# One-hots of a graph network's weighted edge stages: made on ScalarE instead of VectorE

**Profile.** The page is one execution under the profiler, slowest core; times in us unless marked ns, Lnnn a source line. Parts: engine busy times, 40 slices in busy tenths (PEclk is TensorE's granted clock), DMA queues, the critical chain, the costliest instruction groups (busy, mean ns, idle before and its releaser), DMA issues. The chain is left out here.

```text
span 8836.3 us, 145087 instructions
## 1 busy us (share of the span) xinstructions
PE 6334.6 (72%) x30117; PEld 4108.4 (46%) x30118; DVE 6572.0 (74%) x17527; ACT 2800.8 (32%) x8101; POOL 5221.3 (59%) x5097
## 2 busy tenths in 40 slices
PE   2799677775687875787875777876566665777775
PEld 2344455554454543555552333433445553554554
DVE  9679878786677765777766878787577665888887
ACT  1789100002565643555532433333011011000000
POOL 0000677771677774766654666665577774766664
PEclk6899777777899997999988988888777776766665
DMA  2000455553344443433345767666455555544554
GB/s 71 0 0 0 110 131 131 131 131 72 103 116 115 111 111 88 129 113 112 114 111 156 197 180 192 187 190 146 104 144 142 145 144 92 132 118 120 125 125 96
DMA packets 709587, 1045.70 MB, mean 118 GB/s; under 512 B 293740, under 2 KB 509804, under 8 KB 708844
## 3 DMA queue, kind: packets, MB, share of 16 engines
q0 software_dynamic: 272384, 792.16, 35.2%
q1 hardware_dynamic: 436460, 245.33, 11.2%
HBM read 968.81 MB, written 68.16 MB: 117 GB/s over the span
## 5 line engine op out<-in xcount | busy, mean ns | idle before, releaser
L940 POOL DMA_INDIRECT rows<-table,slots x5088 | 5219.0, 1026 | 2532.6 <-issue 1459.0
L1029 PE MATMUL ps_sum<-rows,onehot 128*128 128x256 f32 (+3 forms) x10176 | 3781.3, 525 | 1342.2 <-DVE rows L1132 432.2
L1029 PEld LDWEIGHTS ps_sum<-rows,onehot 128*128 128x128 f32 x10176 | 2299.6, 238 | 2295.3 <-issue 1301.5
L1140 DVE TENSOR_TENSOR acc<-acc,ps_sum 128x256 f32 (+3 forms) x4208 | 1895.0, 450 | 1158.9 <-DVE acc L1140 465.9
L1084 DVE TENSOR_TENSOR onehot<-iota_row,slots 128x512 f32<-128x512 f32 x1272 | 870.0, 684 | 51.7 <-DMA slots<-slots_by_dst 29.6
L278 PE MATMUL ps_part_half<-tiles_half,lanes_half 128*128 128x440 f16 x3200 | 713.7, 369 | 99.6 <-DVE tiles_half L162 90.0
L966 ACT ACTIVATE raw<-score 128x32 f32<-128x32 f32 (+1 forms) x440 | 96.5, 219 | 1968.2 <-DVE score L1119 1956.5
L1010 PEld LDWEIGHTS ps_own<-sall,turned 128*128 128x128 bf16 x7776 | 422.1, 100 | 613.7 <-issue 527.1
L1010 PE MATMUL ps_own<-sall,turned 128*128 x7776 | 475.7, 170 | 277.6 <-DVE turned L1101 274.0
L174 ACT ACTIVATE lanes_half<-dist_half,code_by_src,neg_code_by_src 128x128 f32<-128x128 f32 x1600 | 659.0, 482 | 46.2 <-ACT dist_half L170 2.1
L1132 DVE TENSOR_TENSOR rows<-rows 128x256 f32<-128x256 f32 x1664 | 658.4, 417 | 0.2 <-issue 0.2
(11 more groups left out here) (332 smaller groups left out, 5738.1 us busy)
## 6 DMA issues: line engine op xcount, KB each, us to landing
rows<-table,slots POOLq DMA_INDIRECT x5088
near<-nodes_by_src SPq DMA_DIRECT2D x440, 128.0 KB
near<-nodes_by_dst SPq DMA_DIRECT2D x416, 128.0 KB
acc<-table SPq DMA_DIRECT2D x147, 128.0 KB
slots<-slots_by_dst SPq DMA_DIRECT2D x832, 4.0 KB
table<-rows_sage_out SPq DMA_DIRECT2D x49, 260.0 KB
x<-acc SPq DMA_DIRECT2D x98, 128.0 KB
acc<-x SPq DMA_DIRECT2D x98, 128.0 KB
```

What stands on the lines that cost most here:

```text
L940: pool.indirect_dma_start(rows[:, u % R, j, :], None, T, bass.IndirectOffsetOnAxis(ap=slots[:, u % S, j, 0:1], axis=0)).then_inc(m.gathere ...
L1029: last = pe.matmul(ps_sum[(GC * u + q) % SUMS][:, 0:summed_cols], onehot[:, u % RO, G * q + j, :], rows[:, u % R, G * q + j, 0:summed_cols ...
L1140: dve.tensor_tensor(place, place, ps_sum[(GC * u + q) % SUMS][:, 0:summed_cols].rearrange("p (b w) -> p b w", b=1), ALU.add).then_inc(m.ad ...
```

**Starting point.**

| what | value |
|---|---|
| median of 3 executions | 8847.88 us (8840.07 to 8850.6) |
| the profiled execution, its own time | 8838.07 us |
| its span in the profile | 8836.3 us |
| TensorE busy | 6334.6 us (72%) |
| VectorE busy | 6572.0 us (74%) |
| ScalarE busy | 2800.8 us (32%) |
| GpSimd busy | 5221.3 us (59%), of which 5219.0 us in 5088 gathers |
| VectorE building 32-bit one-hots, all six stages | 870.0 us in 1272 instructions |
| granted TensorE clock, mean | 0.81 |

**Computes.**

```python
# layer 0 (8 heads of 32)
s = leaky_relu(scores_src[src] + scores_trg[trg], 0.2)
exp_s = exp(s - max(s))
denom = segment_sum(exp_s, trg)
out = segment_sum(proj[src] * (exp_s / (denom[trg] + 1e-16))[:, :, None], trg) + skip

# layer 1: two SAGE layers, unweighted
msg_sum = segment_sum(x[src], dst)

# layer 2: eight heads, concatenated, and then one head over the result
e = exp(-leaky_relu(s_src[src] + s_dst[dst], 0.2))
h_prime = segment_sum(e[:, None] * h[dst], src)

# layer 3 (4 heads of 64, with self loops)
ex = exp(alpha - amax[dst])
agg = segment_sum((ex / denom[dst])[:, :, None] * h[src], dst)
```

**Change tried.** In weighted stages of at most 256 columns (the first, the one-head and the last) ScalarE makes the one-hot: four Abs of 128x128 give |lane - target| into a new buffer, then one Relu of 128x512 gives max(0, 1 - distance). VectorE no longer builds it there. TensorE waits for the one-hot beside the weights. ScalarE does this two chunks ahead, after the exponential of the chunk one ahead.

```diff
--- before.py
+++ after.py
@@ -814,6 +814,7 @@
     slots_at, gathered_at, nodes_at = list(m.slots_at), list(m.gathered_at), list(m.nodes_at)
     hw = feat // heads if heads else 0
     act_tiles = 1 if feat > D else 0
+    act_onehot = weights and feat <= D
     slot_rows = m.meta[way].rearrange("(p t) k -> p t k", p=P)
     place_of = m.block_of[way] if step is None else m.place_of[way]
     sall = m.sall[m.scores_in]
@@ -828,6 +829,8 @@
         nodes = slots[:].bitcast(F32)
         rows = sb("rows", [P, R, C, width])
         onehot = sb("onehot", [P, RO, C, P])
+        if act_onehot:
+            apart = sb("apart", [P, C, P])
         if weights:
             near = sb("near", [P, NR, C * P], BF16)
             turned = sb("turned", [P, 2, C * P], BF16)
@@ -967,6 +970,24 @@
                                    bias=m.neg_bound[:, 0:1] if mode == "gat" else 0.0,
                                    scale=-1.0 if mode == "neg" else 1.0).then_inc(m.exped, 1)
 
+                def make_onehot(n, i, u):
+                    if not below(n, RO):
+                        act.wait_ge(m.summed, g0 + GC * (n - RO + 1))
+                    wait(act, m.onehot_built, c0 + n)
+                    act.wait_ge(m.slots_in[u % S], in_slots(i, u))
+                    for j in range(C):
+                        last = act.activation(apart[:, j, :], m.iota_row[:], ACT.Abs, bias=nodes[:, u % S, j, 1:2], scale=-1.0)
+                    last.then_inc(m.apart_made, 1)
+                    act.wait_ge(m.apart_made, w0 - m.apart_from + n + 1)
+                    act.activation(onehot[:, u % RO, :, :], apart[:], ACT.Relu, bias=m.ones[:, 0:1], scale=-1.0).then_inc(m.onehot_built, 1)
+                if act_onehot:
+                    for n in range(2):
+                        make_onehot(n, 0, n)
                 if weights:
                     exponentials(0, 0)
 
@@ -979,6 +1000,8 @@
                             weigh(n, u)
                         if weights and not (isinstance(n, int) and n + 1 >= CHUNKS):
                             exponentials(n + 1, u + 1)
+                        if act_onehot and not (isinstance(n, int) and n + 2 >= CHUNKS):
+                            make_onehot(n + 2, i, u + 2)
                         if hooked(n):
                             half.make_lanes(act, n, u)
                         next(steps, None)
@@ -1015,6 +1038,8 @@
                 def sums(n, i, u):
                     if weights:
                         pe.wait_ge(m.weighted, w0 + n + 1)
+                        if act_onehot:
+                            pe.wait_ge(m.onehot_built, c0 + n + 1)
                         if act_tiles:
                             pe.wait_ge(m.act_weighted, at["act_weighted"] + n + 1)
                     else:
@@ -1148,8 +1173,9 @@
                     split_own()
                     for n in range(2):
                         build_turned(n, 0, n)
-                for n in range(2):
-                    build_onehot(n, 0, n)
+                if not act_onehot:
+                    for n in range(2):
+                        build_onehot(n, 0, n)
                 dve.wait_ge(m.vec_step, step_of(dve.memset(m.acc[:, 0:NN * summed_cols], 0.0)))
                 if weights:
                     for sem, done in score_steps(0, 0, 0):
@@ -1170,7 +1196,8 @@
                         if not last_two:
                             if weights:
                                 build_turned(n + 2, i, u + 2)
-                            build_onehot(n + 2, i, u + 2)
+                            if not act_onehot:
+                                build_onehot(n + 2, i, u + 2)
                         if weights:
 
                             scores = iter(()) if last_one else score_steps(n + 1, i, u + 1)
@@ -1213,6 +1240,7 @@
         m.at["wchunk"] += CHUNKS
     if act_tiles:
         m.at["act_weighted"] += CHUNKS
+        m.apart_from += CHUNKS
     for u in range(CHUNKS):
         m.gathered_at[u % R] += 16 * C
         m.slots_at[u % S] += 16
@@ -2660,6 +2688,8 @@
         m.nodes_turned = sem("nodes_turned")
         m.nodes_copied = sem("nodes_copied")
         m.nodes_stored = sem("nodes_stored")
+        m.apart_made = sem("apart_made")
+        m.apart_from = 0
         m.turned_built = sem("turned_built")
         m.own_scored = sem("own_scored")
         m.scored = sem("scored")
```

**Effect.** The kernel now needs 1.6% less time.

With the change the kernel takes 8707.94 us (median of 4 executions, 8705.13 to 8715.06) against 8848.82 us for the kernel before: 140.9 us less, a ratio of 0.9844 with a 95% interval of 0.9827 to 0.9861. The forecast was 8775 us with a range of 8735 to 8828 us, so the direction was right and the gain about twice what was said.

A forecast was written before the change was run, and what follows sets the result against it. GpSimd's gathers were taken to set the pace almost everywhere, with VectorE delaying them only in the last stage. About 70 us less there, and a few more from gathers stretched less, gave 8775 us, range 8735 to 8828 us.

The forecast's parts named there:

- Direction: Whole kernel: faster by over 0.2% with chance 0.80, within 0.2% with 0.14, slower by over 0.2% with 0.06.
- next to nothing: First and one-head stages: GpSimd's gathers set the pace, VectorE 80% busy has slack, so relieving it gives almost no gain.
- 69 us forecast: Last stage: 0.68 us of VectorE saved in each of 101 waiting chunks, 69 us of some 130 us available.
- ScalarE's side: Last stage: ScalarE, 7% busy, takes some 2.3 us more a chunk without making the next exponential later.
- The slower kernel of 8880 us: Last stage: ScalarE's 2.3 us delays node steps' activations and copies, about 8880 us; chance 0.06 of slower by over 0.2%.
- a few more: Gathers: a few us less beyond about 70 us, because VectorE's traffic stretches them less.

**Why the prediction was off.**

**Direction and the place of the gain: right.** The change took a compare of 684 ns a chunk from VectorE in three stages, and most of the gain was forecast for the last stage. It came there: 91.7 us of the 137.7 us that the three stages gained between the two profiled executions (the medians fell by 140.9 us, from 8848.8 to 8707.9 us). With ScalarE's one-hots in the last stage alone the kernel was 75.7 us faster than before. That is the main cause of the outcome: **VectorE set the pace in most chunks of the last stage, and 139 of its 207 chunk periods got shorter, by 0.62 us in the mean (one from 4.71 to 4.09 us).** The other third came from the first and the one-head stage, for which next to nothing was forecast.

**The size in the last stage: 69 us forecast, 92 us measured.** The term that was mis-sized is the number of chunks. The forecast multiplied 0.68 us by the 101 times that GpSimd waited for a free row buffer. But a wait is the end of a debt that grew over many chunks: the ring of five buffers takes up VectorE's delay first, and only when it is empty of free buffers does GpSimd wait. All the chunks that build up the debt, and those that pay it back, are at VectorE's pace. In the traces 139 of 207 chunk periods shrank by 0.4 to 0.9 us, together 85.7 us. The 101 also came near by luck: of the 98 of them in this stage 35 were only the usual 0.3 us between gathers, and the 63 real stalls would have made it 43 us. The trace of the kernel before showed that the waits were too few: from 7500 to 8700 us VectorE waited for gathered rows in only 8 chunks, for 5.6 us in all. That alone would have said too much, about 135 us (an estimate, 0.68 us times nearly 200 chunks), because once VectorE is faster GpSimd's gathers are the limit: in the first 30 chunks of the stage, without node steps, only 9 got shorter by so much.

**ScalarE's side: right in the main.** Four Abs of 388 ns and one Relu of 722 ns a chunk were expected to hide. With no engine building one-hots in the last stage after its first five chunks, that stage took 1234.1 us, against 1238.8 us with ScalarE building them. Against the kernel with ScalarE's one-hots in that stage alone (1244.8 us) it was 10.7 us shorter, and the median 18.0 us, so a small cost of exponentials or node steps that come later is not excluded. The slower kernel of 8880 us, which was feared from that, did not come.

**The first and the one-head stage: next to nothing forecast, 22.8 and 23.2 us measured.** The forecast said that GpSimd's gathers set the pace there and that VectorE had slack. This is the step that failed, and in two ways:

- In the one-head stage GpSimd did set the pace, but the length of a gather was taken as a constant of GpSimd. It depends on VectorE. With the compare made again for nothing, both operands in SBUF, the mean gather was 1.008 us; with the same compare reading its wide operand from PSUM, and VectorE as busy, 0.971 us, and the 880 gathers took 33.2 us less. The change took one instruction with two SBUF operands from VectorE, and the gathers went from 1.004 to 0.977 us. The forecast did allow "a few more" for gathers stretched less, some 4 us of its sum; in this stage and the first the busy time of the gathers fell by 45.2 us.
- In the first stage VectorE had no slack at all, though it was busy only 80% of the time. Of 800 us it was busy 643.3 us, and nearly all the rest was spent between its own adds (82.6 us, 0.21 us each), at adds for which the profile names no releaser (53.3 us) or on TensorE (14.6 us); it waited for gathered rows 5.9 us. The adds without a named releaser are those before which it loads block numbers into its registers, every fifth chunk. Both engines were full at the same pace. With the compare made again but reading from PSUM, the gathers fell to 0.960 us and the stage still took 1089.8 us, like the 1091.7 us of before: GpSimd then waited 53.0 us for buffers. So shorter gathers alone, with the compare still on VectorE, did not shorten this stage. That is not the whole proof that the 22.8 us needed less time on VectorE, as in that kernel another instruction of VectorE also took 12 us more in 800. How the two share the gain when both change at once, as in the change itself, the runs don't separate.

The Trainium skill, page "SBUF — State Buffer", section "Who interferes with whom", says that an instruction of VectorE with two inputs in SBUF contends with an instruction of GpSimd that reads SBUF, and that one with at most one such input does not, unless it runs in a mode that uses both of VectorE's ports. The runs agree for the compare: it lengthened the gathers with two SBUF operands (1.008 us) and not with one (0.960 and 0.971 us). The same section infers from an earlier probe that such a two-input `tensor_tensor` does not hold up the making of descriptors. These gathers, which read their row numbers from SBUF, did take longer beside it; which part of a gather waits, no run here separates.

**What to carry to other kernels.**

To count the iterations in which an engine sets the pace, don't count the waits of the engine behind it, which a ring of buffers hides and defers, and of which some are only its usual gap. Look whether the engine itself ever waits for its input, and then ask how much faster the next engine allows the iteration to be: here the first look gives some 135 us for the last stage (an estimate), and 92 us came. A busy share of 80% is not slack when the other 20% are the gaps between dependent instructions of the same engine and its register loads. And where GpSimd's gathers run without a pause, a VectorE instruction with two SBUF operands beside them can have a second price, in their length. For this compare it went away both with the move to ScalarE and with one operand in PSUM; in a stage where VectorE is full, only the move made the stage shorter.

**What the runs showed of the hardware.**

- The same 128x512 32-bit compare took 0.68 us on VectorE with its lane numbers in SBUF or in PSUM (681 ns and 675 ns in the first stage), while the gathers beside it changed from 1.008 to 0.960 us. Where this operand lay did not change the compare's own time, only that of the gathers.
- With VectorE's 128x512 bf16 `turned`, which reads one wide SBUF operand, it is VectorE that waits. In the first stage before, 55 of 205 `turned` (from 950 to 2060 us) took 0.46 to 0.60 us and the others 0.35 to 0.41 us. All 55 started 0.46 to 0.60 us after the start of a gather and ended 1.06 or 1.07 us after it, and these gathers kept their usual 0.95 us. Two such rows are below. When the compare beside it read PSUM, more of them fell into this stretch of a gather (119 of 205, against 59 with the operand in SBUF), and the mean rose from 391 to 467 ns from 1100 to 1900 us.
- Two engines can both be full at one pace and neither shows a wait for the other: in the first stage before, from 1100 to 1900 us, GpSimd waited no more than its usual 0.3 us for buffers and VectorE 5.9 us for rows.

```profile
1508.65 0.95 POOL L940 DMA_INDIRECT rows<-table,slots  x1 [0.30 <-issue]
...
1509.24 0.47 DVE L1101 TENSOR_SCALAR turned<-near,part_col 128x512 bf16<-128x512 bf16 x1
```
